# The masked spread of the turned key sums moves from VectorE to ScalarE in a vision transformer's attention stage

## What was changed

ScalarE writes both masked copies, after the second key exponential.

VectorE's `spread`, one multiplication by the mask tile for each of the two head groups, goes. ScalarE gets a `spread` of two activations (Copy with a scale per row, read from the mask tile), one for each of the two copies, over both groups at once. It stands in `front(b + 1, ..., 1)`, behind the key exponential and ahead of the exponential of the key norms. So that one access pattern covers both groups, `kuw` gets six steps of equal length and `attend` other offsets for the second group. The wait for the masks moves from VectorE to ScalarE.

```diff
-        kuw = sb("kuw", [128, 2, 3 * STEP + 3 * WIN + 2 * UC])
+        kuw = sb("kuw", [128, 2, 6 * STEP])
@@ ScalarE
-                def front(b, s, t, first=False, turn=None):
+                def spread(b, s):
+
+                    if not (isinstance(b, int) and b < 2):
+                        act.wait_ge(att_ps, b - 1)
+                    act.wait_ge(ku_ps, b + 1)
+                    src = p_qk[0:PK, 2 * D:2 * D + 6 * UC].rearrange("p (a g c) -> p g a c", a=3, g=2)
+                    win = kuw[0:PK, s, :].rearrange("p (g a w) -> p g a w", g=2, a=3)
+                    for e in range(2):
+                        act.activation(win[:, :, :, UC * e:UC * e + UC], src, ACT.Copy, scale=umask[0:PK, 0, e, 0:1])\
+                           .then_inc(kuw_done, 1)
+
+                def front(b, s, t, first=False, turn=None, spreads=False):
...
                     act.activation(ek[:, s, t, :, 0:HALF], p_kd[0:HT, :, 0:HALF],
                                    ACT.Exp, bias=kmx[0:HT, 2:3]).then_inc(ek_done, 1)
+                    if spreads:
+                        spread(b - 1, 1 - s)
                     act.wait_ge(ss_done, n + 1)
                     act.activation(dk[:, s, t, :], ss[:, s, t, NH:2 * NH], ACT.Exp, scale=-0.125)\
                        .then_inc(dk_done, 1)
...
                 act.wait_ge(eqt_set, 2)
+                act.wait_ge(mask_set, 3)
...
                     if more:
-                        front(b + 1, 1 - s, 1, turn=None if first else (b - 1, 1 - s))
+                        front(b + 1, 1 - s, 1, turn=None if first else (b - 1, 1 - s), spreads=True)
                     else:
                         act.wait_ge(kd_ready, 2 * B + 1)
                         turned(b - 1, 1 - s)
+                        spread(b, s)
@@ VectorE
-                dve.wait_ge(mask_set, 3)
-                def spread(b, s):
-
-                    if not (isinstance(b, int) and b < 2):
-                        dve.wait_ge(att_ps, b - 1)
-                    dve.wait_ge(ku_ps, b + 1)
-                    for g in range(2):
-                        at0 = g * (3 * WIN + 2 * UC)
-                        src = p_qk[0:PK, 2 * D:2 * D + 6 * UC].rearrange("p (a g c) -> p a g c", a=3, g=2)[:, :, g, :]
-                        dve.tensor_tensor(
-                            kuw[0:PK, s, at0:at0 + 3 * STEP].rearrange("p (a w) -> p a w", a=3)[:, :, 0:2 * UC]
-                            .rearrange("p a (e c) -> p a e c", e=2),
-                            src.unsqueeze(2).to_broadcast([PK, 3, 2, UC]), umask[:, :, :, :], ALU.mult)\
-                           .then_inc(kuw_done, 1)
...
                     if more:
                         squares(b + 1, 1 - s, 1)
-                    spread(b, s)
                     if more:
                         query_max(b + 1, 1 - s, 1)
                         shift(b + 1, 1 - s)
@@ TensorE, attend
+                            at0 = p // 3 * (3 * STEP - 2 * UC) + WIN * (p % 3)
                             mm = pe.matmul(p_qt[0:HT, 1, col:col + WIN], eqt[:, s, p, HT * t:HT * t + HT],
-                                           kuw[:, s, WIN * p:WIN * p + WIN], start=(p == 0), stop=(p == PAIRS - 1),
+                                           kuw[:, s, at0:at0 + WIN], start=(p == 0), stop=(p == PAIRS - 1),
                                            skip_group_check=True)
```

## The program it belongs to

```python
pooled = x.reshape(B, 12, 14, 16, 14, 16).sum(axis=(3, 5))
h = einsum('bcij,ce->bije', pooled, channel_weights).reshape(B, 196, 192)
# attention: q, k, v from h; features of q and k
q1 = ratio * (exp(q @ proj.T - diag_q - max_q) + 1e-4)
k1 = ratio * (exp(k @ proj.T - diag_k - max_all) + 1e-4)
kv = einsum('bhnm,bhnd->bhmd', k1, v)
z = 1 / einsum('bhnm,bhm->bhn', q1, k1.sum(axis=2))
h = h + (einsum('bhnm,bhmd->bhnd', q1, kv) * z) @ W_proj + b_proj
# experts: top 2 of 8 by h @ Wg, softmax of the two scores, gelu in between
h = h + sum_k p_k * (gelu(h @ W1[e_k] + b1[e_k]) @ W2[e_k] + b2[e_k])
```

## The kernel as it stood

| | |
|---|---|
| time, median of 3 runs | 1626.58 us (1626.46 to 1626.89) |
| the profiled execution's own time | 1629.69 us |
| its span | 1627.9 us |
| busy in the span: PE / PEld | 1163.7 us (71%) / 949.3 us (58%) |
| busy: DVE / ACT / POOL | 1178.1 us (72%) / 776.4 us (48%) / 650.1 us (40%) |
| spread on DVE, first to last start | 466.8 to 1008.1 us, 128 instructions, median 234 ns |

### Profiler output for the unedited kernel

The page is one execution under the profiler, slowest core; times in us unless marked ns, Lnnn a source line. Parts: engine busy times, 40 slices in busy tenths (PEclk is TensorE's granted clock), DMA queues, the critical chain, the costliest instruction groups (busy, mean ns, idle before and its releaser), DMA issues. The chain is left out here.

```text
span 1627.9 us, 28157 instructions
## 1 busy us (share of the span) xinstructions
PE 1163.7 (71%) x7941; PEld 949.3 (58%) x7941; DVE 1178.1 (72%) x2668; ACT 776.4 (48%) x2097; POOL 650.1 (40%) x690
## 2 busy tenths in 40 slices
PE   0303243345789999999999998599999999999500
PEld 0203132133468777777777776488888888888400
DVE  5685988898667888888888986377656556556385
ACT  1433323433046555655556554366666666666300
POOL 6000000000023276766767667265676544444300
PEclk9999999999999999999999999799999999999855
DMA  9999999996000111111111111466777666666398
GB/s 379 426 428 377 399 411 402 386 426 213 1 1 12 42 66 36 39 39 38 39 36 41 37 38 46 115 194 193 235 222 225 188 181 184 187 177 183 120 343 326
DMA packets 150892, 302.46 MB, mean 186 GB/s; under 512 B 53105, under 2 KB 117027, under 8 KB 140067
## 3 DMA queue, kind: packets, MB, share of 16 engines
q1 hardware_dynamic: 100012, 244.46, 42.1%
q0 software_dynamic: 23280, 42.66, 7.9%
q10 hardware_dynamic: 27527, 14.48, 3.0%
HBM read 242.30 MB, written 58.88 MB: 185 GB/s over the span
## 5 line engine op out<-in xcount | busy, mean ns | idle before, releaser
L1824 POOL DMA_INDIRECT y_d<-work x224 | 217.4, 971 | 229.9 <-ACT work L1668 174.6
L1026 DVE TENSOR_REDUCE h<-h 128x14 f32<-128x3584 f32 x63 | 244.5, 3881 | 74.1 <-DMA h<-in_x_dram 74.1
L471 POOL DMA_INDIRECT slots_d<-h,work x256 | 249.9, 976 | 68.5 <-issue 65.3
L1636 PE MATMUL p_qt<-us,work 128*128 128x192 f32 x1344 | 231.8, 329 | 14.3 <-issue 14.3
L1636 PEld LDWEIGHTS p_qt<-us,work 128*128 128x128 f32 x1344 | 216.9, 190 | 27.8 <-issue 27.8
L846 ACT ACTIVATE h<-h 128x256 f32<-128x256 f32 x294 | 117.5, 401 | 229.1 <-DMA h<-in_x_dram 121.3
L778 POOL TENSOR_TENSOR work<-work 98x528 f32<-98x528 f32 x128 | 136.5, 1067 | 165.1 <-DVE s L1180 95.2
L1741 DVE TENSOR_TENSOR xtr<-p_kd,xtr 128x512 fp32r<-128x512 f32 x112 | 71.7, 682 | 141.0 <-ACT xtr L1685 141.0
L1459 PE MATMUL p_qt<-kuw,work 128*98 128x104 f32 x1536 | 149.2, 254 | 0.5 <-DVE kuw L1190 0.5
L1459 PEld LDWEIGHTS p_qt<-kuw,work 128*98 128x98 f32 x1536 | 148.3, 167 | 1.1 <-DVE kuw L1190 0.6
L1675 ACT ACTIVATE work<-p_qk,work 128x512 f32<-128x512 f32 x56 | 38.6, 689 | 158.8 <-PE p_qk L1627 158.7
(11 more groups left out here) (282 smaller groups left out, 2810.8 us busy)
## 6 DMA issues: line engine op xcount, KB each, us to landing
h<-in_x_dram SPq DMA_DIRECT2D x84, 1792.0 KB, 13.1
work<-slots_d SPq DMA_DIRECT2D x56, 400.0 KB, 3.7
work<-y_d SPq DMA_DIRECT2D x64, 294.0 KB
us<-in_L_ffn_W_dram SPq DMA_DIRECT2D x56, 288.0 KB
us<-in_L_ffn_W_dram SPq DMA_DIRECT2D x56, 192.0 KB
us<-in_L_ffn_W_dram SPq DMA_DIRECT2D x112, 96.0 KB
out_dram<-h ACTq DMA_DIRECT2D x32, 294.0 KB
work<-in_L_ffn_b_dram SPq DMA_DIRECT2D x56, 96.0 KB
```

The source lines that it names most:

```text
L471: pool.indirect_dma_start(out=slots_d[:, :], out_offset=bass.IndirectOffsetOnAxis(ap=hbi[:, k, n:n + 1], axis=0), in_=h2v[:, n, :], in_off ...
L1026: dve.tensor_reduce(strips[:, r % RING, s, :], xt[:, s, :].rearrange("p (k j l) -> p j k l", k=PATCH, l=PATCH), AX.XY, ALU.add).then_inc(p ...
L1636: mm = pe.matmul(p_qt[:, q // 2, D * (q % 2):D * (q % 2) + D], hid[:, m, 128 * q:128 * q + 128], w2t[:, s, m, :], start=(m == 0), stop=(m ...
L1824: pool.indirect_dma_start(out=y_d[:, :], out_offset=bass.IndirectOffsetOnAxis(ap=ydst[:, s, q:q + 1], axis=0), in_=ys[:, s, q, :], in_offs ...
```

## On the chip

Run time went down by 1.2%.

The changed kernel takes 1606.95 us (median of 4 runs) against 1626.74 us before (by now also 4 runs), 19.8 us less; the ratio is 0.9875, with a 95% interval from 0.9859 to 0.9892. The profiled execution took 1606.08 us, with a span of 1604.2 us.

The account below looks back on a forecast made before the run. The prediction took VectorE to bound the attention stage's images with gating work and TensorE the others. 24.5 us off on VectorE less 2 us back through ScalarE gave 22.5 us off, 1604 us, between 1597 and 1614.

Parts of the forecast that it names:

- The term for VectorE: Attention stage, 35 gated images: taking the spread off VectorE shortens its chain by 0.7 us each, 24.5 us off.
- The step that failed: Gated images: everything VectorE does after the spread, up to the reciprocal TensorE waits for, comes 0.7 us earlier.
- The term for ScalarE: 29 other images: two added activations of 0.25 to 0.3 us delay attend by 0 to 0.1 us, 2 us back.
- The slower outcome: Activations of 445 ns delay attend 0.4 us in 29 images, gated ones gain nothing: about 1638 us; chance of slower 0.07.

## Afterwards

### Why the prediction was right, and which terms were off

**The main cause.** The gain comes from the images in which VectorE carries gating work besides its usual work. There VectorE's chain sets the image, and the spread, 0.74 us of waiting for the turned sums and of multiplying, is gone from it. The 35 images with a gating part went from a mean of 9.15 us to 8.63 us, 18.2 us in all; with the two images that build the expert table and the last one it is 20.1 us in the trace, and 19.8 us by the medians. Images without gating stayed at TensorE's pace, 7.96 us to 7.97 us for the same image before and after.

Most of the gain came by way of GpSimd. Its multiplication of the key features starts as VectorE's shift of the queries ends and takes 1.06 us, and the gating products on VectorE that read both inputs from SBUF are held until it ends. Without the spread the shift ends earlier, so the multiplication does too, and the gating is held for a shorter time: the first product took 0.93 us before and 0.42 us after in part 2 of the gating (each gated image carries one of five parts, 0 to 4). With the multiplication cut to a quarter in both kernels (which leaves out the norm factor for nine of twelve heads in half of the tokens) the change was worth only 7.0 us (1611.46 to 1604.42 us).

**What was right, and what was luck.** The prediction said that VectorE limits the gated images and TensorE the others, and so it was. Its 1604 us stands 3 us from the 1606.95 us measured, but two terms that were too large partly cancel, and most of what the gated images gained reached them by a way that the prediction did not have. That their gain came near the forecast size is luck. The prediction also left out the 1.9 us that the images with the expert table and the last one gained.

**Wait and work both count, and don't add up.** With the spread on ScalarE but VectorE still waiting for the turned sums, the kernel gained 12.7 us; with the spread on VectorE but moved behind the query maximum, where its input is ready, it gained 13.8 us. So two thirds of the gain were to be had by order alone, without another engine. The two halves sum to 26.5 us, the change gave 19.8. In the traces of both, VectorE comes to its next instructions behind the shift, the statistics of the image before, as early as in the changed kernel (5.67 us after the reciprocal in parts 2 and 3); what they lack lies behind that, in gating that is held longer.

**The term for VectorE was too large.** The prediction took 0.7 us off each of 35 gated images, 24.5 us; it was 0.52 us on average, 18.2 us. The step that failed is that everything behind the spread moves forward whole, up to the reciprocal. Measured from the reciprocal before, the shift ends 0.67 to 0.76 us earlier in four of the five parts, as forecast (0.18 in part 1), but the statistics start only 0.11 us earlier on the mean of all five. There VectorE now waits for the projected rows, which come from TensorE by way of ScalarE: 0.25 to 0.48 us in each gated image, where the kernel before had hardly any such wait. In parts 2 and 3 ScalarE's copy of the rows ends 5.64 us after the reciprocal with or without the change. The other 0.41 us of the 0.52 lie between the statistics and the next reciprocal, where the held products are shorter. By parts, 0 and 2 gained 0.67 and 0.68 us, parts 3 and 4 0.54 and 0.53, and part 1 0.17. In part 1 the rows came later after the reciprocal than before (6.20 in place of 5.64 us), because the image ahead of it was hardly late any more. In the changed kernel the statistics of the two images stand 8.04 us apart (731.81 to 739.85), near the 7.97 us of an image at TensorE's pace:

```profile
731.81 0.62 DVE L1200 BATCH_NORM_STATS2 bn<-h 98x6 f32<-98x192 f32 x2 [0.34 <-ACT h L971]
...
739.85 0.62 DVE L1200 BATCH_NORM_STATS2 bn<-h 98x6 f32<-98x192 f32 x2 [0.44 <-ACT h L971]
```

**Why that wait cost no more than this.** The wait for the rows runs under the hold: while VectorE waits, GpSimd multiplies, and gating that began then would have been held. With the multiplication cut to a quarter the kernel before alone gained 16.8 us, and the changed kernel 2.5 us by the medians of separate measurements (1606.95 to 1604.42 us), so the two savings overlap for the most part. Moving the statistics behind the gating, so as not to wait there, gained nothing in the changed kernel (1611.03 us) and cost 13 us in the kernel before (1640.57 us): the gating then met the multiplication and was held.

**The term for ScalarE was too large as well.** The prediction charged 2 us for a delay of the attend products; there was none: the images without gating took as long as before. Each activation took 321 ns (median), a little over the 250 to 300 ns of the estimate, but the pair overlaps and took 0.54 us. The last query exponential then ended 0.07 us before the attend weights load, out of 0.49 us that had been free. The slower outcome that the prediction named, attend later by 0.4 us in every image without gating, needed 445 ns for each. The Trainium skill, "ScalarE: Activation LUTs", section "What ACT_TABLE_LOAD costs", gives 186 ns + 0.833 ns per column, and about 93 ns more for a scale read from a column. By it an estimate for 78 columns is 344 ns; the trace, with 321 ns, is 7% below that.

### What to carry to other kernels

Ask in which stretches the engine that a change unloads is the last to arrive: here 35 of 64 images brought 18 of the 20 us, though VectorE was 76% busy even in an image where TensorE sets the pace (6.04 of 7.96 us). When an instruction with a wait sits on such a chain, try it first a place later on its own engine; that alone gave 13.8 of 19.8 us here. And follow the shortened chain to its next wait, here the statistics, before the whole of the saving is counted, and to what it starts on other engines, here GpSimd's multiplication: that one's earlier end was worth more than the earlier arrival.

### What the runs showed of the hardware

While GpSimd's multiplication ran, VectorE's products of two SBUF tiles, and a copy from SBUF to SBUF, did not get through: a product took 0.93 us beside the 1.06 us multiplication and 0.28 us when that was cut to 0.40 us, and a copy 0.82 us in place of 0.17. The profile books this as busy time of VectorE, not as idle time, so no list of waits shows it. Reductions (0.29 us) and the statistics (0.35 us each) ran beside it unhindered. The Trainium skill, "SBUF — State Buffer", section "Who interferes with whom", has that rule: a VectorE instruction with two SBUF inputs, or a copy in one of its two-port modes, and a GpSimd instruction that reads SBUF exclude each other for a whole instruction, and whichever starts second waits. The traces agree for VectorE as the second; GpSimd's multiplication took 1.06 to 1.09 us wherever it was whole, so that no run shows GpSimd waiting, and none shows in which mode the copy ran. In part 4 a product with one input in PSUM ran in 0.27 us beside the multiplication, and the next one with both inputs in SBUF took 0.83 us:

```profile
639.05 1.06 POOL L778 TENSOR_TENSOR work<-work 98x528 f32<-98x528 f32 x1 [1.01 <-DVE s L1180]
639.34 0.27 DVE L363 TENSOR_TENSOR work<-p_qd,work 98x128 f32<-98x128 f32 x1
639.64 0.16 DVE L363 TENSOR_TENSOR work<-work,p_qd 128x8 f32<-128x8 f32 x1
639.72 0.83 DVE L363 TENSOR_TENSOR work<-work 98x256 f32<-98x256 f32 x1
```

In the changed kernel that last product, begun after the multiplication had ended, took 0.59 us.
